# A row gather in a one-core macaron network: who weighs and adds the gathered rows

## The diff under test

GpSimd is left with the gathers alone: the multiplications, additions and fills are gone from its program. Units are of 32 rows instead of 64, on four buffers instead of two. VectorE multiplies a unit by its weights and adds the 16 rows of each head in one reduction. Where in VectorE's program a unit stands is fixed when the program is built: `sum_landed(dve, us)`, put in many places, moves an estimated clock on and puts in the units that should have landed by it (1.26 us a row, 8 us to land, 2.6 us a sum), and `sum_until` puts in those that must be done. The diff, with some of the places where `sum_landed` is put:

```diff
@@ -58,17 +58,18 @@
         "table_ready", "v_scored", "weights_ready")
 
 
-FLIGHT = ("indices_ready", "weights_done", "landed0", "landed1", "landed2", "rows_summed", "rows_used", "nudged",
-          "layers_read", "stage_done", "stage_open", "loaded")
-SLOTS = 2
-HG = 4
+FLIGHT = ("indices_ready", "weights_done", "landed0", "landed1", "landed2", "rows_weighed", "rows_used",
+          "stage_done", "stage_open", "loaded")
+SLOTS = 4
+HG = 2
 RG = HG * KP
 GPT = HP // HG
 RING = 10
-STEPS = (6, 18, 30, 42, 52)
+ROW_US = 1.26
+SUM_US = 2.6
+LAND_US = 8.0
 LANES = 3
 FLYING = 3
-assert 2 * (FLYING - 1) <= STEPS[0]
 
 
 class Core:
@@ -109,14 +110,14 @@
         self.wt = sb("wt", [P, RING, HP, KP])
         self.merged = sb("merged", [P, 2, T, D])
         self.vkeep = sb("vkeep", [P, D])
-        self.nudge = sb("nudge", [P, 1])
 
     def open(self, block):
 
         self.block, self.stages_done = block, 0
         self.loads = 0
-        self.chosen = self.sums = self.finishes = self.nudges = 0
-        self.read_after = {}
+        self.chosen = self.sums = 0
+        self.now = self.gathered = 0.0
+        self.indexed, self.freed = {}, {}
 
     def unique(self, name):
 
@@ -163,7 +164,7 @@
 
         return self.loads + 16 * n
 
-    def gather(self, pool, n, behind):
+    def gather(self, pool, n):
 
         s, slot = self.sem, n % SLOTS
         i, part = n // GPT % RING, n % GPT
@@ -179,47 +180,54 @@
             pool.indirect_dma_start(self.got[slot][:, j, :], None, self.a["L3_ffn_expert_v"],
                                     bass.IndirectOffsetOnAxis(self.expert[:, i, col:col + 1], 0))\
                 .then_inc(s[f"landed{pair % LANES}"], 16)
-            if behind and j in STEPS:
-                self.weigh(pool, n - 1, STEPS.index(j))
-            else:
-                if self.nudges:
-                    pool.wait_ge(s["nudged"], self.nudges)
-                pool.memset(self.nudge[:, :], 0.0).then_inc(s["nudged"], 1)
-                self.nudges += 1
-
-    def landed(self, pool, pair):
-
-        pool.wait_ge(self.sem[f"landed{pair % LANES}"], 32 * (pair // LANES + 1))
-
-    def weigh(self, pool, n, step, last=False):
-
+
+    def landed(self, eng, pair):
+
+        eng.wait_ge(self.sem[f"landed{pair % LANES}"], 32 * (pair // LANES + 1))
+
+    def sum_rows(self, dve):
+
+        n = self.sums
         s, slot = self.sem, n % SLOTS
         i, part = n // GPT, n % GPT
         layer, t = i // T, i % T
         rows = self.got[slot][:, :, :]
-        byhead = rows.rearrange("p (h k) d -> p h k d", k=KP)
-        if step == 0:
-            if part == 0:
-                pool.wait_ge(s["weights_done"], i + 1)
-            if last:
-                for pair in range(RG * (n + 1) // 2 - FLYING, RG * (n + 1) // 2):
-                    self.landed(pool, pair)
-            pool.tensor_tensor(rows, rows, self.wt[:, i % RING, HG * part:HG * part + HG, :].rearrange("p h k -> p (h k)")
-                               .unsqueeze(2).broadcast_to([P, RG, HD]), ALU.mult).then_inc(s["rows_summed"], 1)
-            self.sums += 1
-        elif step < 4:
-            k = KP >> step
-            pool.wait_ge(s["rows_summed"], self.sums)
-            pool.tensor_tensor(byhead[:, :, 0:k, :], byhead[:, :, 0:k, :], byhead[:, :, k:2 * k, :],
-                               ALU.add).then_inc(s["rows_summed"], 1)
-            self.sums += 1
-        else:
-            pool.wait_ge(s["rows_summed"], self.sums)
-            if t == 0 and part == 0 and layer >= 2:
-                pool.wait_ge(s["layers_read"], self.read_after[layer - 2])
-            d0 = HD * HG * part
-            pool.tensor_tensor(self.merged[:, layer % 2, t, d0:d0 + HD * HG].rearrange("p (h d) -> p h d", d=HD),
-                               byhead[:, :, 0, :], byhead[:, :, 1, :], ALU.add).then_inc(s["rows_used"], 1)
+        for pair in range(RG * (n + 1) // 2 - FLYING, RG * (n + 1) // 2):
+            self.landed(dve, pair)
+        if part == 0:
+            dve.wait_ge(s["weights_done"], i + 1)
+        dve.tensor_tensor(rows, rows, self.wt[:, i % RING, HG * part:HG * part + HG, :].rearrange("p h k -> p (h k)")
+                          .unsqueeze(2).broadcast_to([P, RG, HD]), ALU.mult).then_inc(s["rows_weighed"], 1)
+        dve.wait_ge(s["rows_weighed"], n + 1)
+        d0 = HD * HG * part
+        dve.tensor_reduce(self.merged[:, layer % 2, t, d0:d0 + HD * HG].rearrange("p (h d) -> p h d", d=HD),
+                          rows.rearrange("p (h k) d -> p h d k", k=KP), AX.X, ALU.add).then_inc(s["rows_used"], 1)
+        self.sums += 1
+
+    def expected(self):
+
+        n = self.sums
+        begin = max(self.gathered, self.indexed[n // GPT], self.freed.get(n - SLOTS, 0.0))
+        return begin + RG * ROW_US
+
+    def sum_next(self, dve):
+
+        end = self.expected()
+        self.now = max(self.now, end + LAND_US) + SUM_US
+        self.freed[self.sums] = self.now
+        self.gathered = end
+        self.sum_rows(dve)
+
+    def sum_landed(self, dve, us):
+
+        self.now += us
+        while self.sums // GPT in self.indexed and self.expected() + LAND_US <= self.now:
+            self.sum_next(dve)
+
+    def sum_until(self, dve, units):
+
+        while self.sums < units:
+            self.sum_next(dve)
...
@@ -340,6 +348,7 @@
             for t in tiles:
                 dve.tensor_scalar(y[:, t, :], x[:, t, :], mv[:, t, 0:1], rstd[:, t:t + 1],
                                   ALU.subtract, ALU.mult).then_inc(s["normalized"], 1)
+            k.sum_landed(dve, 9.8)
 
         @block.tensor
         def _(pe):
...
@@ -1297,6 +1313,7 @@
                                           ALU.add).then_inc(s["v_ready"], 1)
                 if variant != 1:
                     split(2, 2, 6, lambda i: 4 + 2 * i + 2)
+                k.sum_landed(dve, (22.0, 50.0, 36.0)[variant])
                 xv = k.x[:, :, :]
                 link(dve.tensor_tensor(xv, xv, bo[:, :].unsqueeze(1).broadcast_to([P, T, D]), ALU.add))
                 if variant == 0:
...
@@ -1479,9 +1496,11 @@
                     dve.tensor_tensor(slope[:, :, :], k.ident[:, :].unsqueeze(1).broadcast_to([P, H, P]),
                                       al[:, 1, :].unsqueeze(2).broadcast_to([P, H, P]), ALU.mult).then_inc(s["weights_ready"], 1)
                     dve.memset(table[:, :], 0.0).then_inc(s["weights_ready"], 1)
+                each = (180.0, 252.0, 280.0)[variant] / sum(e[0] == "max" for e in plan)
                 for e in plan:
                     if e[0] == "max":
                         _, r, f, hh, qt, ch, width = e
+                        k.sum_landed(dve, each)
                         dve.wait_ge(s["filled"], r + 1)
                         dst = part[:, f % 2, qt % 4, hh, ch:ch + 1]
                         bank = ps[:, 5 + r % 3, 0:width]
...
@@ -1579,9 +1598,7 @@
         def _(pool):
             g0, g1 = GPT * tiles0, GPT * (tiles0 + N)
             for n in range(g0, g1):
-                k.gather(pool, n, n > g0)
-            for step in range(len(STEPS)):
-                k.weigh(pool, g1 - 1, step, True)
+                k.gather(pool, n)
 
         @block.tensor
         def _(pe):
...
@@ -1664,9 +1681,11 @@
             def choose(i):
                 slot = (tiles0 + i) % RING
                 wt = k.wt[:, slot, :, :]
+                k.sum_landed(dve, 2.0)
                 dve.wait_ge(s["probs_ready"], i + 1)
                 top16(lambda n: top[:, n // 2, n % 2, :], lambda n: topi[:, n // 2, n % 2, :],
                       lambda n: score[:, i % 2, n, :], lambda n: rest[:, n, :], 2 * HP)
+                k.sum_landed(dve, 18.0)
                 link(dve.tensor_copy(topf[:, :, :, :], topi[:, :, :, :]))
 
                 link(dve.scalar_tensor_tensor(out=topf[:, :, 0, :], in0=topf[:, :, 0, :], scalar=float(UNIT),
...
@@ -1683,7 +1702,9 @@
                     r += m
                 link(last)
                 top16(lambda n: best[:, n, :], lambda n: besti[:, n, :], lambda n: cand[:, n, :], lambda n: crest[:, n, :], HP)
+                k.sum_landed(dve, 11.0)
                 if tiles0 + i >= RING:
+                    k.sum_until(dve, GPT * (tiles0 + i - RING + 1))
                     dve.wait_ge(s["rows_used"], GPT * (tiles0 + i - RING + 1))
                 dve.tensor_tensor(wt, best[:, :, :], best[:, :, 0:1].broadcast_to([P, HP, KP]),
                                   ALU.subtract).then_inc(s["max_taken"], 1)
...
@@ -1699,6 +1720,8 @@
                 link(dve.scalar_tensor_tensor(out=expf[:, :, :].rearrange("p h k -> p (h k)"), in0=first[:, 1, :],
                                               scalar=float(NS // UNIT), in1=first[:, 3, :], op0=ALU.mult, op1=ALU.add))
                 dve.tensor_copy(k.expert[:, slot, :], expf[:, :, :].rearrange("p h k -> p (h k)")).then_inc(s["indices_ready"], 1)
+                k.now += 15.0
+                k.indexed[tiles0 + i] = k.now
 
                 dve.wait_ge(s["exponentiated"], i + 1)
```

(12 more changed lines are left out.)

## The computation

```python
scores_a = jnp.einsum('bthd,hsd->bths', h, keys_a)
scores_b = jnp.einsum('bthd,hsd->bths', h, keys_b)
top_a_s, top_a_i = jax.lax.top_k(scores_a, K)          # K = 16
top_b_s, top_b_i = jax.lax.top_k(scores_b, K)
...
top_scores, top_pos = jax.lax.top_k(prod_s_flat, K)
top_expert_idx = jnp.take_along_axis(prod_i_flat, top_pos, axis=-1)
top_weights = jax.nn.softmax(top_scores, axis=-1)
sel_v = expert_v[top_expert_idx]                       # 16384 rows of 32 numbers
weighted_v = jnp.einsum('bthk,bthkd->bthd', top_weights, sel_v)
expert_out = activation * weighted_v
merged = expert_out.reshape(B, T, Dm)
proj = merged @ W_out.T
```

## Baseline

| | before |
|---|---|
| median of three runs | 13,128.66 us (13,127.42 to 13,128.88) |
| span of the profiled execution | 16,370.3 us |
| GpSimd (POOL) busy | 9,813.4 us, 60% |
| VectorE (DVE) busy | 6,380.6 us, 39% |
| TensorE (PE) busy | 5,288.3 us, 32% |
| ScalarE (ACT) busy | 2,414.5 us, 15% |
| first gather starts in the profile | 1,442.3 us |

### Its profile

One profiled execution on the slowest core, in us unless ns is written; L12 is line 12 of the kernel. 1 busy time (PEld: TensorE's weight loads), 2 busy tenths in 40 slices (PEclk: granted clock), 3 DMA queues, 4 the chain that ended last, 5 costly groups with the idle time before them and its releaser, 6 DMA issues.

```text
span 16370.3 us, 99111 instructions
## 1 busy us (share of the span) xinstructions
PE 5288.3 (32%) x25608; PEld 2602.0 (16%) x25608; DVE 6380.6 (39%) x22280; ACT 2414.5 (15%) x3237; POOL 9813.4 (60%) x16484
## 2 busy tenths in 40 slices
PE   7883032650146103372023600448113350010000
PEld 3342010320123001131011300113002120000000
DVE  4654531454423443164432444225442245205400
ACT  3431011230013001131001300124000120000000
POOL 0003878118873687704887288750688728888887
PEclk8886565775557556586555755668555675555555
DMA  2110020100020002010002001201001200000000
GB/s 34 25 28 8 12 37 12 28 8 16 17 33 7 11 13 39 11 26 11 16 18 32 6 12 19 33 15 21 12 16 22 27 6 12 17 15 12 16 13 13
DMA packets 439186, 296.87 MB, mean 18 GB/s; under 512 B 190700, under 2 KB 400044, under 8 KB 438380
## 3 DMA queue, kind: packets, MB, share of 16 engines
q1 hardware_dynamic: 175032, 154.61, 5.8%
q0 software_dynamic: 262144, 134.74, 5.6%
q10 hardware_dynamic: 1440, 1.18, 0.0%
HBM read 204.96 MB, written 6.72 MB: 13 GB/s over the span
## 4 chain that ended last, share of the span: by engine, by line
DVE 21%; PE 21%; issue 21%; another core or an unknown queue 17%; POOL 15%; ACT 2%; DMA 1%; SPq 0%; ACTq 0%; DVEq 0%; PEldq 0%; POOLq 0%; PEld 0%
POOL got L179 11%; PE ps L1393 4%; PE ps L1376 3%; PE ps L1341 3%; DVE a_part L1495 3%; POOL nudge L187 2%; DVE p_topi L1645 1%; DVE ps L1658 1%; DVE p_topi L1649 1%; DVE p_rest L1642 1%; DVE ps L1660 1%; DVE p_first L1662 1%; PE ps L590 1%; PE ps L477 1%
## 5 line engine op out<-in xcount | busy, mean ns | idle before, releaser
L179 POOL DMA_INDIRECT got<-in_L_ffn_expert_v,expert x8192 | 7848.9, 958 | 6004.3 <-DVE expert L1701 4256.4
L1495 DVE TENSOR_REDUCE a_part<-ps 128x1 f32<-128x512 f32 (+3 forms) x2304 | 1380.2, 640 | 1765.3 <-remote 1141.6
L1442 ACT ACTIVATE a_ex<-ps 128x1024 f32<-128x1024 f32 (+2 forms) x1408 | 1322.8, 965 | 2876.5 <-remote 1783.1
L1341 PE MATMUL ps<-a_ka,a_qa 96*128 96x512 bf16 (+11 forms) x3584 | 1092.1, 388 | 1541.6 <-DVE a_part L1495 623.0
L187 POOL MEMSET nudge<- 128x1 f32 x7612 | 888.6, 117 | 498.7 <-remote 388.0
L1763 PE MATMUL ps<-ident,merged 128*128 128x128 f32 x128 | 34.7, 389 | 3419.0 <-DMA p_lnb<-in_L_ffn_ln_b 1978.5
L1376 PE MATMUL ps<-a_qa,a_ka 99*128 99x512 bf16 (+12 forms) x3584 | 935.1, 358 | 351.4 <-issue 172.6
L1601 PE MATMUL ps<-p_keys,p_hT 32*128 32x256 f32 x1024 | 123.5, 623 | 2648.8 <-ACT p_score L1621 1470.0
L1393 PE MATMUL ps<-a_ex,a_va 128*32 128x512 f32 (+3 forms) x5632 | 804.6, 647 | 73.3 <-ACT a_ex L1442 61.6
L1341 PEld LDWEIGHTS ps<-a_ka,a_qa 96*128 96x128 bf16 (+3 forms) x3584 | 342.6, 106 | 2219.7 <-DVE a_part L1495 959.2
L1630 ACT ACTIVATE wt<-wt 128x128 f32<-128x128 f32 x64 | 19.8, 309 | 4548.3 <-DVE wt L1688 3831.4
(11 more groups left out here) (319 smaller groups left out, 10158.9 us busy)
## 6 DMA issues: line engine op xcount, KB each, us to landing
got<-in_L_ffn_expert_v,expert POOLq DMA_INDIRECT x8192
a_qa<-a_parts SPq DMA_DIRECT2D x288, 128.0 KB
a_ka<-a_parts SPq DMA_DIRECT2D x288, 128.0 KB
e_w<-in_L_ffn_W SPq DMA_DIRECT2D x64, 128.0 KB
e_w<-in_L_ffn_W SPq DMA_DIRECT2D x8, 1024.0 KB
p_wi<-in_L_ffn_W_inT SPq DMA_DIRECT2D x12, 256.0 KB
p_wo<-in_L_ffn_W_outT SPq DMA_DIRECT2D x12, 256.0 KB
x<-in_L_attn_x SPq DMA_DIRECT2D x2, 1024.0 KB
```

The costliest lines, as they stand in the source:

```text
L179: pool.indirect_dma_start(self.got[slot][:, j, :], None, self.a["L3_ffn_expert_v"], bass.IndirectOffsetOnAxis(self.expert[:, i, col:col + ...
L1341: last = pe.matmul(bank[:, c0:c1], qa[0:rows, h, qt * P:(qt + 1) * P], ka[0:rows, h, ch * HALF + c0:ch * HALF + c1], start=True, stop=True)
L1442: act.activation(ex[:, 2 * (n // 2 % 2) + pair, :, 0:width], ps[:, 2 * (n % 2):2 * (n % 2) + 2, 0:width], ACT.Exp, scale=0.25).then_inc(s[ ...
L1495: dve.tensor_reduce(dst, bank, AX.X, ALU.max).then_inc(s["freed"], 1)
```

## Timing with the edit

Run time went down by 7.1%.

| | before | after |
|---|---|---|
| median | 13,128.35 us (13,127.42 to 13,128.88, 4 runs) | 12,194.6 us (12,184.05 to 12,201.4, 4 runs) |
| ratio | | 0.9291, 95% interval 0.9277 to 0.9304 |
| span of the profiled execution | 16,370.3 us | 12,199.4 us |
| GpSimd busy | 9,813.4 us | 8,021.2 us |
| VectorE busy | 6,380.6 us | 6,881.6 us |

The change takes 934 us away. The profiled execution of after is as long as a timed one, that of before is not; so the two spans can't be compared with each other, but the rows of one operation can.

A forecast was written before the change was run, and what follows sets the result against it. The prediction took GpSimd to bound the kernel nearly from its first gather to the end: 13,129 - 1,032 (weighing) - 350 (fills) = 11,747 us, plus 100 for badly placed sums, about 11,850 us, range 11,300 to 12,750.

The forecast's parts named there:

- the forecast of 1,032 us for them: On GpSimd, the multiply and first three additions (468.0 + 563.7 us) leave, nearly all on the path.
- 350 us for leaving out the one-element memset: On GpSimd, fills cost at most 1,387 us (888.6 busy, 498.7 idle ahead); a quarter, 350 us, was counted as gain.
- this time would grow when the fill was gone: Between GpSimd's gathers, the 0.19 us of issue behind the fill was expected to grow without it.
- 100 us of loss from sums in badly estimated places: Sums placed by estimates: too early holds VectorE, too late holds the gathers; 100 us added.
- VectorE's own share: VectorE gains 256 pairs of passes, about 1.23 us each, so 630 us, mostly free in its idle time.
- The step that was false, and harmless: GpSimd's 12,114 us outside index waits, if the same without the profiler, leave 1,015 us of 13,128.66 for all waiting.
- The strongest rival: Gathers without a fill take or land longer: 1.55 us a row, ending at 13,700 us; slower by over 0.2%: 0.14.

## Afterwards

### Why the prediction was nearly right, and where it was off

The forecast was 11,850 us in a range from 11,300 to 12,750; 12,194.6 were measured, in the range and 345 us above the forecast.

**What moved the time.** The kernel before was bound by GpSimd from its first gather to its last, and 1,092 us of GpSimd's work was weighing and adding; the change hands that work to VectorE, which had room for it. With the multiplication and three of the four additions left out of the kernel before, fills in their place and nothing given to VectorE, the time fell from 13,136 to 12,150 us (one run), so these steps stood on the path with 986 us. That is the cause of the 934 us that the change gained, and the forecast of 1,032 us for them was the right term, 46 us too large: a step stood in a gap of 0.30 us between gathers that shrinks to 0.16 us behind it, so a part of each step was free. The prediction left the fifth step out, the last addition, which the change took off GpSimd as well: about 42 us (an estimate: 128 times its 0.47 us less the 0.14 us of gap that it hid). So 986 and 42 come to 1,028 us, and that 1,032 us fits all five steps is luck.

**The fill.** The prediction counted 350 us for leaving out the one-element memset behind each gather. This is the term that was mis-sized. With the fill put back into the changed kernel it took 12,224.4 us against 12,194.6; with the fill left out of the kernel before, 13,108.7 against 13,136.1. The times of the first pair were taken beside runs of the kernel before that differ by 8 us; by the ratios to these the first pair is 17 us apart. So the fill cost some 17 to 30 us, though the profile books 984 us of busy time on it: gathers start 1.25 us apart with the fill (0.94 gather, 0.12 fill, 0.19 issue) and without it (0.94 gather, 0.30 issue). The line was in view before the run: 0.19 us of "issue" between the fill and the next gather, idle time with no wait named. The prediction said that this time would grow when the fill was gone, and then still took off a quarter of the fills.

**VectorE's sums.** The prediction expected 100 us of loss from sums in badly estimated places. The size was near by luck, as the reason was another. The places cost GpSimd next to nothing: apart from the start it waited 32 us for VectorE's indices, and no wait for a free buffer is named, while VectorE stood waiting 2,456 us for rows, off the path. The loss came from the multiply itself. With VectorE's multiplication left out, the changed kernel took 12,067.3 us, 127 us less (135 by the ratios to before), and GpSimd's gathers 141.6 us less, with its waits unchanged. In the trace a gather that starts just inside a multiply takes 1.91 us instead of 0.94, while one beside the reduction that follows takes 0.94. Not every gather beside a multiply is held: of 287 that start while one runs, 164 take over 1.1 us (all of these end 0.81 to 0.82 us after the multiply does), and the average is 0.55 us for each of the 256 multiplies. Beside the reductions none of 255 takes over 0.953 us, so VectorE's being busy is not what holds a gather.

The Trainium skill, GPSIMD Engine Reference, section "Key points", says that GpSimd shares its SBUF interfaces with VectorE and that VectorE instructions with two SBUF inputs are among those that contend. The trace agrees: the multiply reads rows and weights, both in SBUF, and lengthens the gather, and the reduction has one input. A comparison in the look-up that reads two tiles of SBUF and writes to PSUM holds gathers too (1.82 us in the trace), so writing the gathered tile isn't what does it. That the interface is the mechanism was not tested by a run of its own, such as a multiply with one operand in PSUM; the look-up has such a multiply, but the 248 gathers that start beside it do so in its last 0.2 us, too late to tell.

VectorE's own share was also mis-sized: the reduction took 1.875 us where the prediction put 1.23, so the sums are 795 us rather than 630. This cost nothing, as VectorE isn't on the path.

**Drawing it up.** Between the profiles of the two kernels without fills, 1,125 us of weighing, with the idle time before it, leave GpSimd. Of these, longer gathers take back 106 us, gaps and waits for landings 78 us, and waits for indices 27 us. That leaves 915 us, where the two spans differ by 912. With the 27 us that the fills cost in the kernel before it is 942 us; 933.8 were measured. The runs added up give less: 986 us for four steps, 42 us for the last addition, less 127 us for the multiply and 32 us for the indices, plus 17 to 30 us for the fills, is 886 to 899 us. The 35 to 48 us between that and the measurement are not assigned; 986 is a single run.

**The step that was false, and harmless.** Of the 16,370 us of the profile of before, GpSimd didn't spend 12,114 waiting for indices. The prediction argued that these take as long without the profiler, leaving 1,015 us for the start, because the profiler stretched only the other engines. But the changed kernel's profile isn't stretched, and its first gather starts at 1,440 us, as in the stretched one (1,442). The start was not stretched; the profile of before was longer later on, and part of that lay in GpSimd's own 12,114 us, such as 388 us of "remote" waits before fills that the two undistorted profiles with fills don't show. In the profile of the kernel before without fills, 13,111.7 us long, the same share is 11,677 us, where the prediction held 12,114. The conclusion held: there GpSimd waits 1,435 us once, at its start, and never again for indices. Why that one profiled execution was so long stays open. The fills alone don't do it, since two other kernels with fills gave profiles as long as their timed runs.

The strongest rival, gathers that take or land longer without a fill, did not happen: the spacing stayed at 1.25 us, and in the changed kernel the waits for landings did not grow: 190 us beyond plain gaps, against 205 us with the fill put back (estimates: 275.7 us less 286 gaps of 0.30, 216.7 us less 62 of 0.19).

### What to carry to other kernels

An engine that shows 60 to 70% busy can be full, as GpSimd was here with 0.94 us of every 1.25: read the spacing of its instructions and whether its idle time has a releaser (something that the profile names as waited for), and sum the work per item against the time per item. A busy instruction that lies in another's issue gap can be almost free: 8,192 fills of 0.12 us in gaps of 0.30 us cost 17 to 30 us, while the steps of 0.5 to 3.7 us were worth moving. Work moved from GpSimd to VectorE can still reach back at GpSimd: count the mean duration of the instructions that stay, before and after, and not the new engine's busy share alone.

### What the runs showed that was not expected

- Two gathers on GpSimd have 0.30 us between them in which the profile names no wait, and a memset of 0.12 us fits into it, with the starts still 1.25 us apart; behind an arithmetic step the gap is 0.16 us.
- The hold between VectorE and GpSimd goes one way: the 256 multiplies took 1,204 to 1,296 ns each, though a gather ran beside 253 of them, while each of the 164 held gathers ended 0.81 to 0.82 us after its multiply, whether it started 0.05 or 0.90 us into it.
- VectorE's reduction over 1,024 elements took 1,875 ns from `got`, where the added elements lie 32 apart, and 1,224 ns from PSUM, where they lie next to each other (the look-up's reduction of the same size). Which of the two differences does it was not tried.
- A profiled execution can be 25% longer than the timed ones of the same kernel, and then show waits that the timed runs don't have: 4,256.4 us for indices, against 1,435.1 us in the same kernel without fills.
